# Last expert layer of an eight-core kernel: the down product as three passes of rounded operands, with its low parts and three units of gate and up low parts made by the Vector engine

## Chip, cores and metric

The kernel runs on all 8 cores of one Trainium2 chip. The metric is the device time of one execution in microseconds, that of the slowest core; the number given is the median of the runs. Each core has TensorE (PE; its weight loads are shown as PEld), VectorE (DVE), ScalarE (ACT), GpSimd (POOL) and the queue SP, which issues the loads. Matmuls write PSUM; everything else lies in SBUF.

## The reference, cut to what matters

Four layers of attention and feed-forward run over x of shape (4, 256, 256); each core computes 128 of the 1024 tokens to the end. Only the last feed-forward part, a mixture of 8 experts of 512 hidden columns with the best two per token, is touched:

```python
hg = jnp.einsum('eih,th->eti', Wg, x_flat)
hu = jnp.einsum('eih,th->eti', Wu, x_flat)
y = jnp.einsum('ehi,eti->eth', Wd, jax.nn.silu(hg) * hu)
return jnp.einsum('eth,te->th', y, cw)
```

All of it is float32. The kernel computes every expert for its 128 tokens and multiplies by cw, which is zero for the experts that were not chosen.

## The kernel before, in words

The five engines run programs of their own, each strictly in the order in which it is written, and meet through counting semaphores. No planner is involved: the order of the work is that of the loops.

A product of float32 operands is made in one of two ways. Either the operands go to TensorE as they are (float32), or each is split into a rounded part (float32r, "hi", one cast) and the rest (operand minus hi, "lo"), and three passes are summed: hi by hi, lo by hi, hi by lo. The earlier expert layers (moe1 to moe3) use three passes for gate and up (L1055) and for down (L1069).

The last layer ("moe4") works in 16 units u of 256 hidden columns, two to an expert. A unit's weights (w for gate and up, 128 x 1024; d for down, 128 x 512) come by one DMA into one of 11 buffers. Per unit, before the change:

- ACT `high_part4(u)` (L764) casts w into gu4_hi, one of 4 slots, once `gate_up4(u - 4)` is through; POOL `low_parts4` (L514) subtracts and writes gu4_lo.
- PE `gate_up4(u)` (L1304): six matmuls of 512 columns (three passes, two halves of the contraction), after the low part.
- ACT silu of gate (L832) into sg4; DVE (L1921) multiplies up, cw and sg4 into h4.
- PE `turn_h4(u)` (L1313): two transposes of h4 into PSUM; ACT (L837) copies them into hT4.
- PE `down4(u)` (L1320): two float32 matmuls, hT4 by d, summed in PSUM bank 7. The profile shows each as two.

PE goes through `gate_up4(u + 2)`, `turn_h4(u)`, `down4(u - 1)` for u from 0; gate_up4 of units 0 and 1 stands ahead of that. ACT goes through silu(u), the copy of h turned (u - 1), `high_part4(u + 4)`. DVE makes h4(u) alone, and once, at u = 2, adds x and xl (L1926), two tiles of SBUF. POOL makes the low parts of units 0 to 3 during the attention before, then an inverse root for the norm, then units 4 to 15 in order. At the end DVE adds the residual (L1929) and SP stores the output.

Of the kernel before, what the change touches and what calls it, by code (L numbers as in the profile page):

```python
# [23 lines left out]
P = 128  # L24
# [117 lines left out]
def build(nc, a, out):  # L142
    ctx = ExitStack()
    with ctx:
        def sb(name, shape, dt=F32):
            return ctx.enter_context(nc.sbuf_tensor(name, shape, dt))
# [72 lines left out]
        rounded = arena("rounded", 41 * 1024, F32R)  # L219
# [15 lines left out]
        hT4 = [small([P, 2, P], at=10 * 1024 if j == 0 else None) for j in range(2)]  # L235
        o3T = [small([P, P]) for _ in range(2)]
# [126 lines left out]
        def _(sp):  # L363
# [46 lines left out]
            for u in range(UNITS):  # L410
                if u == 0:

                    sp.wait_ge(sem("attn2_y_ready"), QUADS)
                elif u == early:
                    sp.wait_ge(sem("down_split"), CHUNKS)
                elif u == before_attn3:
                    sp.wait_ge(sem("attn_o_done"), QUADS + QUADS3)
                elif u >= len(units):
                    sp.wait_ge(sem("down_done"), CHUNKS + u - len(units) + 1)
                sp.dma_start(units[u % len(units)], a["moe4_w"][u]).then_inc(sem(f"unit{u % len(units)}_loaded"), 16)  # L420
# [6 lines left out]
        def _(pool):  # L427
# [79 lines left out]
            inverse_root("ln3")  # L507
            inverse_root("attn3", rstd2)

            def low_parts4(units):  # L510
                for u in units:

                    pool.wait_ge(sem("gu4_hi_made"), u + 1)
                    G.tensor_tensor(gu4_lo[u % SPLIT4], unit_parts(u)[0], gu4_hi[u % SPLIT4].bitcast(F32), ALU.subtract  # L514
                                    ).then_inc(sem("gu4_split"), 1)

            low_parts4(range(SPLIT4))
            inverse_root("moe4", n=1)
            low_parts4(range(SPLIT4, UNITS))


        @block.scalar
        def _(act):
# [233 lines left out]
            split_xT("moe3")  # L757
            moe_silu("moe3")

            def high_part4(u):  # L760
                act.wait_ge(sem(f"unit{u % len(units)}_loaded"), 16 * (u // len(units) + 1))
                if u >= SPLIT4:
                    act.wait_ge(sem("gu_ready"), CHUNKS + u - SPLIT4 + 1)
                A.copy(gu4_hi[u % SPLIT4], unit_parts(u)[0]).then_inc(sem("gu4_hi_made"), 1)  # L764


            act.wait_ge(sem("down_done"), CHUNKS)
            high_part4(0)
            high_part4(1)
            save_x("ln3", 1)  # L770
            A.copy(xl[:, 0, :], ps[:, 0, 0:D]).then_inc(sem("xl_saved"), 1)
            move_xnT("attn3")
# [12 lines left out]
                A.copy(o3T[p % 2], ps[:, 6, 0:P]).then_inc(sem("attn3_oT_ready"), 1)  # L785

            move_keys(0)
            high_part4(2)
            move_keys(1)
            high_part4(3)  # L790
# [36 lines left out]
            for u in range(UNITS + 1):  # L827
                if u < UNITS:
                    act.wait_ge(sem("gu_ready"), CHUNKS + u + 1)
                    if u >= 2:  # L830
                        act.wait_ge(sem("h4_made"), u - 1)
                    A.activation(sg4[u % 2], ps[:, u % SLOT_BANKS4, 0:D], ACT.Silu).then_inc(sem("sg4_ready"), 1)  # L832
                if u >= 1:
                    act.wait_ge(sem("moe4_h_turned"), u)
                    if u >= 3:
                        act.wait_ge(sem("down_done"), CHUNKS + u - 2)
                    A.copy(hT4[(u - 1) % 2].rearrange("p j t -> p (j t)"), ps[:, 3 + (u - 1) % 2, 0:D]  # L837
                           ).then_inc(sem("moe4_hT_ready"), 1)
                if u + SPLIT4 < UNITS:
                    high_part4(u + SPLIT4)  # L840


        @block.tensor
        def _(pe):
# [453 lines left out]
            def gate_up4(u):  # L1298
                if u >= SLOT_BANKS4:
                    pe.wait_ge(sem("h4_made"), u - SLOT_BANKS4 + 1)  # L1300
                pe.wait_ge(sem("gu4_split"), u + 1)
# [38 lines left out]
        def _(dve):  # L1340
# [574 lines left out]
            for u in range(UNITS):
                dve.wait_ge(sem("gu_ready"), CHUNKS + u + 1)
                dve.wait_ge(sem("sg4_ready"), u + 1)
                if u >= 2:
                    dve.wait_ge(sem("moe4_h_turned"), u - 1)
                e = u * 2 * P // F4  # L1920
                V.scalar_tensor_tensor(h4[u % 2], ps[:, u % SLOT_BANKS4, D:2 * D], cw[:, 0, e:e + 1], sg4[u % 2],  # L1921
                                       ALU.mult, ALU.mult).then_inc(sem("h4_made"), 1)
# [112 lines left out]
```

## Time and profile before

| | us |
|---|---|
| median of 3 runs | 325.4 |
| lowest, highest | 324.71, 348.92 |
| profiled execution, its own time | 328.26 |
| its span, slowest core (core 2) | 326.4 |
| spans of the 8 cores | 318.0 to 326.4 |
| busy: PE, DVE, ACT, POOL | 281.0, 197.9, 175.5, 147.1 |

The span runs from the first to the last instruction of the slowest core; the execution's own time is 1.9 us longer. Busy time is summed over the whole span, and matmuls are pipelined, so PE's busy share is no measure of its speed. The last expert layer takes the stretch from 283.7 to 324.3 us of the span. All shapes are partitions x elements.

### The profile page before, as it was taken

How to read it: one execution, taken by the hardware profiler on the slowest of the kernel's cores; microseconds unless marked ns; L12 is line 12 of the kernel's file. 1: busy time of each engine (PE TensorE's matmuls, PEld its weight loads, DVE VectorE, ACT ScalarE, POOL GpSimd, SP SyncE). 2: the span in 40 equal slices, each digit the busy share in tenths (PEclk: the TensorE clock that was granted, in tenths of full speed). 3: DMA queues.
4: the chain of work that ended last, by engine and by line, in shares of the span. 5: the costliest groups of instructions: out<-in, count | busy, mean ns of one | idle time of the engine just before them, and what ended most of it. 6: DMA issues, size and time to landing. Idle time of an engine off the chain costs nothing.

```text
span 326.4 us, 5180 instructions; the slowest of 8 cores (318.0 to 326.4 us)
## 1 busy us (share of the span) xinstructions
PE 281.0 (86%) x1786; PEld 225.8 (69%) x1786; DVE 197.9 (61%) x510; ACT 175.5 (54%) x430; POOL 147.1 (45%) x141
## 2 busy tenths in 40 slices
PE   0186999879987799999979999998788987899996
PEld 0142855869945677865869999985765965478885
DVE  3779667975649988463718556663676774441211
ACT  1576656736314575755673766623633843276551
POOL 2010003568404652323295888832617500079970
PEclk9999799979999989999798999999799995999999
DMA  5999930164940000001063654382035000749300
GB/s 138 251 277 309 299 140 2 48 193 127 253 171 0 0 0 3 2 2 48 2 186 109 187 165 145 97 288 101 2 137 248 2 1 2 276 146 311 137 0 16
DMA packets 13564, 39.36 MB, mean 121 GB/s; under 512 B 2603, under 2 KB 4139, under 8 KB 13323
## 3 DMA queue, kind: packets, MB, share of 16 engines
q1 hardware_dynamic: 13539, 39.04, 38.3%
q8 instruction: 14, 0.23, 0.3%
q14 instruction: 11, 0.09, 0.1%
HBM read 38.90 MB, written 0.13 MB: 120 GB/s over the span
## 4 chain that ended last, share of the span: by engine, by line
PE 65%; DVE 18%; issue 4%; ACT 4%; POOL 4%; DMA 3%; SPq 1%; DVEq 0%
PE ps L1055 14%; PE ps L1069 8%; PE ps L1304 7%; PE ps L1320 4%; PE ps L1146 4%; DMA big<-in_w3T 3%; PE ps L1229 2%; PE ps L1190 2%; PE ps L866 2%; PE ps L1252 2%; PE ps L1217 2%; DVE ps L1739 2%; PE ps L1164 2%; POOL rstd L432 2%; PE ps L896 2%
## 5 line engine op out<-in xcount | busy, mean ns | idle before, releaser
L438 POOL TENSOR_TENSOR rounded<-raw,rounded 128x512 fp32r<-128x512 f32 (+1 forms) x43 | 51.1, 1191 | 42.8 <-ACT rounded L532 42.8
L1055 PE MATMUL ps<-x_hi,rounded 128*128 128x256 f32 x312 | 55.5, 303 | 1.4 <-POOL rounded L438 0.8
L1055 PEld LDWEIGHTS ps<-x_hi,rounded 128*128 128x128 f32 x312 | 46.2, 204 | 2.6 <-DVE x_hi L1394 0.8
L432 POOL TENSOR_TENSOR rstd<-rtmp,neghalf 128x2 f32<-128x2 f32 (+1 forms) x10 | 7.4, 739 | 89.6 <-DVE rtmp L1359 65.8
L1069 PE MATMUL ps<-rounded 128*128 128x256 f32 x258 | 38.5, 290 | 3.7 <-DVE rounded L1708 3.4
L1069 PEld LDWEIGHTS ps<-rounded 128*128 128x128 f32 x258 | 34.3, 195 | 5.2 <-issue 2.7
L675 ACT ACTIVATE big<-ps 128x256 f32<-128x256 f32 x43 | 16.6, 386 | 38.8 <-PE ps L1055 38.8
L444 POOL TENSOR_TENSOR rounded<-raw,rounded 128x256 fp32r<-128x256 f32 x43 | 31.8, 741 | 4.6 <-ACT rounded L538 4.6
L1055 PE MATMUL ps<-x_lo,rounded 128*128 128x256 f32 x156 | 33.0, 294 | 0.0
L1700 DVE TENSOR_TENSOR ps<-ps,big 128x512 f32<-128x512 f32 (+1 forms) x22 | 15.0, 681 | 21.3 <-PE ps L896 11.2
L1055 PEld LDWEIGHTS ps<-x_lo,rounded 128*128 128x128 f32 x156 | 25.9, 204 | 0.1
L859 PE MATMUL ps<-zero,ident 128*128 128x512 bf16 x102 | 25.8, 404 | 0.0
L532 ACT CAST rounded<-raw 128x512 fp32r<-128x512 f32 (+1 forms) x43 | 25.4, 595 | 0.0
L1708 DVE CAST rounded<-ps 128x512 fp32r<-128x512 f32 (+1 forms) x22 | 14.9, 679 | 15.5 <-PE ps L1069 15.1
L514 POOL TENSOR_TENSOR rounded<-big,rounded 128x1024 fp32r<-128x1024 f32 x10 | 23.5, 2377 | 1.2 <-ACT rounded L764 1.2
L1921 DVE SCALAR_TENSOR_TENSOR small<-ps,cw,small 128x256 f32<-128x256 f32 x16 | 7.7, 484 | 26.2 <-ACT small L832 26.2
L1304 PE MATMUL ps<-rounded,x_hi 128*128 128x512 f32 x64 | 22.2, 431 | 0.3 <-DVE x_lo L1399 0.3
L728 ACT ACTIVATE ps<-ps,nmx 128x256 f32<-128x256 f32 x32 | 14.2, 445 | 8.7 <-DVE nmx L1739 8.6
L1146 PE MATMUL ps<-KT_hi,rounded 128*128 128x256 f32 x64 | 14.3, 303 | 5.0 <-DVE big L1808 2.7
L859 PEld LDWEIGHTS ps<-zero,ident 128*128 128x128 bf16 x102 | 10.1, 104 | 12.2 <-issue 2.9
L538 ACT CAST rounded<-raw 128x256 fp32r<-128x256 f32 x43 | 18.1, 420 | 0.0
L1739 DVE CUSTOM_DVE_ANT_0 ps<-ps,out 128x256 f32<-128x256 f32 x32 | 12.8, 454 | 8.1 <-PE ps L1146 8.0
(305 smaller groups left out, 617.7 us busy)
## 6 DMA issues: line engine op xcount, KB each, us to landing
raw<-in_moe_w SPq DMA_DIRECT2D x35, 384.0 KB, 3.9
big<-in_moe_w SPq DMA_DIRECT2D x10, 768.0 KB, 5.8
raw<-in_moe_w SPq DMA_DIRECT2D x6, 768.0 KB, 6.4
big<-in_Wo SPq DMA_DIRECT2D x1, 2048.0 KB, 18.1
raw<-in_moe_w SPq DMA_DIRECT2D x8, 256.0 KB, 2.6
big<-in_WuqT SPq DMA_DIRECT2D x1, 768.0 KB, 13.7
big<-in_w1T SPq DMA_DIRECT2D x1, 704.0 KB, 7.7
big<-in_w3T SPq DMA_DIRECT2D x1, 704.0 KB, 11.4
```

The source lines that it names most:

```text
L438: G.tensor_tensor(gate_lo[n % GATE_SLOTS][:, 0:width], raw[:, n % RAW, 0:width], gate_hi[n % GATE_SLOTS][:, 0:width].bitcast(F32), ALU.sub ...
L444: G.tensor_tensor(down_lo[n % DOWN_SLOTS], raw[:, n % RAW, gate_width(n):chunk_width(n)], down_hi[n % DOWN_SLOTS].bitcast(F32), ALU.subtra ...
L514: G.tensor_tensor(gu4_lo[u % SPLIT4], unit_parts(u)[0], gu4_hi[u % SPLIT4].bitcast(F32), ALU.subtract).then_inc(sem("gu4_split"), 1)
L532: A.copy(gate_hi[n % GATE_SLOTS][:, 0:width], raw[:, n % RAW, 0:width]).then_inc(sem("gate_hi_made"), 1)
L538: A.copy(down_hi[n % DOWN_SLOTS], raw[:, n % RAW, gate_width(n):chunk_width(n)]).then_inc(sem("down_hi_made"), 1)
L675: A.activation(kept_sg[:, c % KEPT, :], ps[:, bank, 0:T], ACT.Silu)
L859: pe.matmul(ps[:, bank, :], ident16[:, :], zero16[:, :], start=True, stop=True)
L1055: ins = pe.matmul(ps[:, c % GU_BANKS, j * T:(j + 1) * T], w[j][:, k, :], v[:, k, :], start=(i == 0), stop=(i == len(passes) - 1))
L1069: ins = pe.matmul(ps[:, 7, t * D:(t + 1) * D], h[i % 2][:, at:at + P], w, start=False, stop=False, skip_group_check=True)
L1146: ins = pe.matmul(o, q[:, (2 * g + h // 2) % 4, h % 2, tt * P:(tt + 1) * P], k[:, :], start=(j == 0), stop=(j == 2))
L1304: ins = pe.matmul(ps[:, u % SLOT_BANKS4, :], v[:, k, 0:P], w[u % SPLIT4][:, k, :], start=(i == 0), stop=(i == len(passes) - 1))
L1739: ins = V.tensor_tensor_reduce(out=score, in0=score, in1=left_out, scale=-scale, scalar=-3.0 * NEG, op0=ALU.add, op1=ALU.min, accum_out=nm ...
```

## The change

The down product of the last layer takes three passes of rounded operands: six matmuls of 256 columns in place of two of float32. For that:

- ACT casts d into d4_hi (3 slots): `high_down4(u)`, for units 0 to 2 during the attention before the layer, ahead of its first move of turned probabilities, and for unit u + 1 at the end of its turn u. The copy of h turned now writes hT4_hi (rounded).
- POOL makes d4_lo for units 0 and 1 ahead of the inverse root. DVE makes it for units 2 to 15 (`low_down4`), 2 slots.
- DVE makes hT4_lo, PSUM minus hT4_hi (`turned_low4`).
- The low parts of gate and up for units 7, 10 and 13 are made by DVE (`low_gate4`), at the end of its turns 4, 7 and 10; POOL makes the other 13.
- The semaphores of the unit loads are counted modulo 7 in place of 11, the arena of rounded tiles grows by 3 KB a partition, and hT4 and o3T move.

```diff
+DOWN4 = 3
+LOW4 = 2
+DVE_LOW4 = (7, 10, 13)
...
-            low_parts4(range(SPLIT4))
+            for u in range(SPLIT4):
+                low_gate4(u)
+            for u in range(LOW4):
+                pool.wait_ge(sem("d4_hi_made"), u + 1)
+                G.tensor_tensor(d4_lo[u], unit_parts(u)[1], d4_hi[u].bitcast(F32), ALU.subtract).then_inc(sem("pool4_low"), 1)
             inverse_root("moe4", n=1)
-            low_parts4(range(SPLIT4, UNITS))
+            for u in range(SPLIT4, UNITS):
+                if u not in DVE_LOW4:
+                    low_gate4(u)
...
+            def high_down4(u):
+                act.wait_ge(sem(f"unit{u % before_attn3}_loaded"), 16 * (u // before_attn3 + 1))
+                if u >= DOWN4:
+                    act.wait_ge(sem("down_done"), CHUNKS + u - DOWN4 + 1)
+                A.copy(d4_hi[u % DOWN4], unit_parts(u)[1]).then_inc(sem("d4_hi_made"), 1)
...
             move_keys(2)
             move_keys(3)
+            for u in range(DOWN4):
+                high_down4(u)
...
                 if u + SPLIT4 < UNITS:
-                    high_part4(u + SPLIT4)
+                    high_gate4(u + SPLIT4)
+                if DOWN4 <= u + 1 < UNITS:
+                    high_down4(u + 1)
...
             def down4(u):
-                _, d = unit_parts(u)
                 pe.wait_ge(sem("moe4_hT_ready"), u + 1)
-                for j in range(2):
-                    ins = pe.matmul(ps[:, 7, 0:D], hT4[u % 2][:, j, :], d[:, j, :], start=False, stop=False,
-                                    skip_group_check=True)
+                if u < LOW4:
+                    pe.wait_ge(sem("pool4_low"), POOL_LOW4.index(("down", u)) + 1)
+                else:
+                    pe.wait_ge(sem("d4_split"), u - LOW4 + 1)
+                d_hi, d_lo = d4_hi[u % DOWN4], d4_lo[u % LOW4]
+                for v, w in ((hT4_hi, d_hi), (hT4_hi, d_lo), (hT4_lo, d_hi)):
+                    for j in range(2):
+                        ins = pe.matmul(ps[:, 7, 0:D], v[u % 2][:, j, :], w[:, j, :], start=False, stop=False,
+                                        skip_group_check=True)
...
+            def turned_low4(u):
+                dve.wait_ge(sem("moe4_hT_hi"), u + 1)
+                V.tensor_tensor(hT4_lo[u % 2], ps[:, 3 + u % 2, 0:D].rearrange("p (j t) -> p j t", j=2),
+                                hT4_hi[u % 2].bitcast(F32), ALU.subtract).then_inc(sem("moe4_hT_ready"), 1)
+
+            def low_down4(u):
+                dve.wait_ge(sem("d4_hi_made"), u + 1)
+                dve.wait_ge(sem("down_done"), CHUNKS + u - LOW4 + 1)
+                V.tensor_tensor(d4_lo[u % LOW4], unit_parts(u)[1], d4_hi[u % DOWN4].bitcast(F32), ALU.subtract
+                                ).then_inc(sem("d4_split"), 1)
+
+            def low_gate4(u):
+                dve.wait_ge(sem("gu4_hi_made"), u + 1)
+                V.tensor_tensor(gu4_lo[u % SPLIT4], unit_parts(u)[0], gu4_hi[u % SPLIT4].bitcast(F32), ALU.subtract
+                                ).then_inc(sem("dve4_low"), 1)
+
+            for u in range(UNITS + 1):
+                if u < UNITS:
...
+                    V.scalar_tensor_tensor(h4[u % 2], ps[:, u % SLOT_BANKS4, D:2 * D], cw[:, 0, e:e + 1], sg4[u % 2],
+                                           ALU.mult, ALU.mult).then_inc(sem("h4_made"), 1)
+                if u >= 1:
+                    turned_low4(u - 1)
+                if LOW4 <= u < UNITS:
+                    low_down4(u)
+                if u + 3 in DVE_LOW4:
+                    low_gate4(u + 3)
                 if u == 2:
```

## Rows read from the trace of the kernel before

**Rows 1.** Span and mean granted TensorE clock, slowest and fastest core.

```profile
core 2: 326.4 us, clock 0.958
...
core 5: 318.0 us, clock 0.995
```

**Rows 2.** Core 2 by stretch: length, busy PE, PEld, DVE, ACT, POOL, clock, DMA.

```profile
229.00:232.00 3.00, 1.34 (x10) 1.04 (x10) 2.90 (x5) 2.52 (x9) 3.00 (x5) 1.00 0.00 0
232.00:235.00 3.00, 3.00 (x19) 2.85 (x18) 2.26 (x4) 1.25 (x4) 2.16 (x4) 0.60 0.03 5
...
290.90:320.60 29.70, 29.70 (x146) 24.84 (x145) 7.81 (x14) 17.50 (x35) 25.40 (x11) 1.00 0.40 133
```

**Rows 3.** Chain that ended last, last layer: start, length, engine, line, instructions.

```profile
298.64 1.39 PE ps L1304 x6
300.03 0.22 PE ps L1313 x2
300.25 0.86 PE ps L1320 x4
...
322.12 1.74 PE ps L1320 x8
```

**Rows 4.** The same chain in an earlier expert layer: its three-pass down product.

```profile
202.36 0.72 PE ps L1069 x6
```

**Rows 5.** Waits in the last layer: who for whom, us, times, longest.

```profile
DVE small L1921 <- ACT small L832: 26.2, 15, 2.5
```

**Rows 6.** Timeline of ACT in one unit: start, length, instruction.

```profile
297.81 0.37 ACT L837 COPY small<-ps 128x256 f32<-128x256 f32 x1 [0.86 <-PE ps L1313]
298.08 1.05 ACT L764 CAST rounded<-big 128x1024 fp32r<-128x1024 f32 x1
299.03 0.39 ACT L832 ACTIVATE small<-ps 128x256 f32<-128x256 f32 x1
```

**Rows 7.** Timeline of DVE in the last layer.

```profile
290.92 1.98 DVE L1926 TENSOR_TENSOR x_res<-x_res,xl 128x256 f32<-128x256 f32 x1
...
297.04 0.48 DVE L1921 SCALAR_TENSOR_TENSOR small<-ps,cw,small 128x256 f32<-128x256 f32 x1 [1.98 <-ACT small L832]
```

**Rows 8.** Timeline of POOL in the last layer.

```profile
290.22 2.39 POOL L514 TENSOR_TENSOR rounded<-raw,rounded 128x1024 fp32r<-128x1024 f32 x1 [0.62 <-ACT rounded L764]
292.56 2.58 POOL L514 TENSOR_TENSOR rounded<-raw,rounded 128x1024 fp32r<-128x1024 f32 x1
295.11 2.39 POOL L514 TENSOR_TENSOR rounded<-big,rounded 128x1024 fp32r<-128x1024 f32 x1
```

**Rows 9.** Timeline of DVE in the third attention, both engines at work.

```profile
100.35 0.69 DVE L1778 TENSOR_TENSOR rounded<-big,rounded 128x512 fp32r<-128x512 f32 x1
...
101.80 0.94 DVE L1774 TENSOR_TENSOR big<-big 64x512 f32<-64x512 f32 x1
```

**Rows 10.** Timeline of POOL in the same stretch.

```profile
100.68 1.51 POOL L487 TENSOR_TENSOR big<-big,qcos 64x512 f32<-64x512 f32 x1 [8.51 <-ACT big L719]
...
102.15 1.72 POOL L487 TENSOR_TENSOR big<-big,qcos 64x512 f32<-64x512 f32 x1
```

**Rows 11.** Groups by line and shape, DVE: busy, mean ns of one.

```profile
L1872 DVE TENSOR_TENSOR big<-ps,rs 128x1024 f32<-128x1024 f32 x4 | 4.9, 1224 | 0.1
...
L1408 DVE TENSOR_TENSOR xn<-xn,tmp 128x512 f32<-128x512 f32 x1 | 0.7, 693 | 0.0
...
L1710 DVE TENSOR_TENSOR rounded<-ps,rounded 128x256 fp32r<-128x256 f32 x1 | 0.4, 424 | 0.0
```

**Rows 12.** DVE L1710, one input in PSUM and one in SBUF: duration ns min, median, max.

```profile
L1710 DVE TENSOR_TENSOR rounded<-ps,rounded x22: 424/691/692, 70.0 to 241.9; 128x512 fp32r<-128x512 f32 x21, 128x256 fp32r<-128x256 f32 x1
```

**Rows 13.** Groups by line and shape, POOL.

```profile
L499 POOL TENSOR_TENSOR rounded<-big,rounded 128x512 fp32r<-128x512 f32 x6 | 7.5, 1274 | 5.0 <-ACT rounded L701 5.0
L494 POOL TENSOR_TENSOR big<-big 64x512 f32<-64x512 f32 x6 | 7.5, 1266 | 9.7 <-DVE big L1752 9.7
```

**Rows 14.** Timeline of ACT in the last attention.

```profile
261.31 0.59 ACT L804 COPY big<-ps 128x512 f32<-128x512 f32 x1
```

**Rows 15.** Timeline of PE in the last attention.

```profile
263.68 0.66 PE L1267 MATMUL ps<-big 128*32 128x128 f32 x16
```

More of the change, by code:

```diff
@@ L78 @@
 SPLIT4 = 4
+DOWN4 = 3
+LOW4 = 2
+DVE_LOW4 = (7, 10, 13)
 SLOT_BANKS4 = 3
+POOL_LOW4 = [("gate", u) for u in range(SPLIT4)] + [("down", u) for u in range(LOW4)] + [
+    ("gate", u) for u in range(SPLIT4, UNITS) if u not in DVE_LOW4]
 NORM = {n: i for i, n in enumerate(("fp8", "ffn0", "attn1", "moe1", "attn2", "moe2", "moe3", "ln3", "attn3", "moe4"))}
@@ L217, in build @@
         kept_sg, kept_u = big([P, KEPT, T], at=16 * 1024), big([P, KEPT, T])
-        rounded = arena("rounded", 41 * 1024, F32R)
+        rounded = arena("rounded", 44 * 1024, F32R)
         h_hi, h_lo = ([rounded([P, 2 * T]) for _ in range(2)] for _ in range(2))
@@ L234, in build @@
         sg4, h4 = ([small([P, T], at=0 if j == 0 and n == 0 else None) for j in range(2)] for n in range(2))
-        hT4 = [small([P, 2, P], at=10 * 1024 if j == 0 else None) for j in range(2)]
-        o3T = [small([P, P]) for _ in range(2)]
+        o3T = [small([P, P], at=12 * 1024 if j == 0 else None) for j in range(2)]
         k3 = [small([P, S], at=0 if j == 0 else None) for j in range(2)]
@@ L249, in build @@
         gu4_lo = [rounded([P, KD, 512]) for _ in range(SPLIT4)]
+        d4_hi, d4_lo = ([rounded([P, 2, D]) for _ in range(n)] for n in (DOWN4, LOW4))
+        hT4_hi, hT4_lo = ([rounded([P, 2, P]), v[:, :, P:T]] for v in (x_hi, x_lo))
         owner = sb("owner", [P, 32], BF16)
@@ L419, in _ @@
                     sp.wait_ge(sem("down_done"), CHUNKS + u - len(units) + 1)
-                sp.dma_start(units[u % len(units)], a["moe4_w"][u]).then_inc(sem(f"unit{u % len(units)}_loaded"), 16)
+                sp.dma_start(units[u % len(units)], a["moe4_w"][u]).then_inc(sem(f"unit{u % before_attn3}_loaded"), 16)
             sp.wait_ge(sem("out_ready"), 1)
@@ L508, in _ @@
             inverse_root("attn3", rstd2)
[L510 to L515, printed above, removed]
-            low_parts4(range(SPLIT4))
+            def low_gate4(u):
+                pool.wait_ge(sem("gu4_hi_made"), u + 1)
+                G.tensor_tensor(gu4_lo[u % SPLIT4], unit_parts(u)[0], gu4_hi[u % SPLIT4].bitcast(F32), ALU.subtract
+                                ).then_inc(sem("pool4_low"), 1)
+            for u in range(SPLIT4):
[3 more added lines that the diff above has]
+                G.tensor_tensor(d4_lo[u], unit_parts(u)[1], d4_hi[u].bitcast(F32), ALU.subtract).then_inc(sem("pool4_low"), 1)
             inverse_root("moe4", n=1)
-            low_parts4(range(SPLIT4, UNITS))
+            for u in range(SPLIT4, UNITS):
+                if u not in DVE_LOW4:
+                    low_gate4(u)
         @block.scalar
@@ L758, in _, with high_gate4 @@
             moe_silu("moe3")
-            def high_part4(u):
-                act.wait_ge(sem(f"unit{u % len(units)}_loaded"), 16 * (u // len(units) + 1))
+            def high_gate4(u):
+                act.wait_ge(sem(f"unit{u % before_attn3}_loaded"), 16 * (u // before_attn3 + 1))
                 if u >= SPLIT4:
@@ L764, in high_part4 @@
                 A.copy(gu4_hi[u % SPLIT4], unit_parts(u)[0]).then_inc(sem("gu4_hi_made"), 1)
+            def high_down4(u):
+                act.wait_ge(sem(f"unit{u % before_attn3}_loaded"), 16 * (u // before_attn3 + 1))
+                if u >= DOWN4:
+                    act.wait_ge(sem("down_done"), CHUNKS + u - DOWN4 + 1)
+                A.copy(d4_hi[u % DOWN4], unit_parts(u)[1]).then_inc(sem("d4_hi_made"), 1)
             act.wait_ge(sem("down_done"), CHUNKS)
-            high_part4(0)
-            high_part4(1)
+            high_gate4(0)
+            high_gate4(1)
             save_x("ln3", 1)
@@ L787, in _ @@
             move_keys(0)
-            high_part4(2)
+            high_gate4(2)
             move_keys(1)
-            high_part4(3)
+            high_gate4(3)
             def exp3(i):
@@ L836, in _ @@
                         act.wait_ge(sem("down_done"), CHUNKS + u - 2)
-                    A.copy(hT4[(u - 1) % 2].rearrange("p j t -> p (j t)"), ps[:, 3 + (u - 1) % 2, 0:D]
-                           ).then_inc(sem("moe4_hT_ready"), 1)
+                    A.copy(hT4_hi[(u - 1) % 2], ps[:, 3 + (u - 1) % 2, 0:D].rearrange("p (j t) -> p j t", j=2)
+                           ).then_inc(sem("moe4_hT_hi"), 1)
                 if u + SPLIT4 < UNITS:
-                    high_part4(u + SPLIT4)
+                    high_gate4(u + SPLIT4)
+                if DOWN4 <= u + 1 < UNITS:
+                    high_down4(u + 1)
         @block.tensor
@@ L1300, in gate_up4 @@
                     pe.wait_ge(sem("h4_made"), u - SLOT_BANKS4 + 1)
-                pe.wait_ge(sem("gu4_split"), u + 1)
+                if u in DVE_LOW4:
+                    pe.wait_ge(sem("dve4_low"), DVE_LOW4.index(u) + 1)
+                else:
+                    pe.wait_ge(sem("pool4_low"), POOL_LOW4.index(("gate", u)) + 1)
                 passes = [(v, w, k) for v, w in ((x_hi, gu4_hi), (x_lo, gu4_hi), (x_hi, gu4_lo)) for k in range(KD)]
@@ L1914, in _, with low_gate4 @@
             route_top2("moe4", 1)
[L1915 to L1922, printed above, removed]
+            def turned_low4(u):
[7 more added lines that the diff above has]
+                                ).then_inc(sem("d4_split"), 1)
+            def low_gate4(u):
+                dve.wait_ge(sem("gu4_hi_made"), u + 1)
[3 more added lines that the diff above has]
+                if u < UNITS:
+                    dve.wait_ge(sem("gu_ready"), CHUNKS + u + 1)
+                    dve.wait_ge(sem("sg4_ready"), u + 1)
+                    if u >= 2:
+                        dve.wait_ge(sem("moe4_h_turned"), u - 1)
+                    e = u * 2 * P // F4
+                    V.scalar_tensor_tensor(h4[u % 2], ps[:, u % SLOT_BANKS4, D:2 * D], cw[:, 0, e:e + 1], sg4[u % 2],
[6 more added lines that the diff above has]
+                    low_gate4(u + 3)
                 if u == 2:
```

1 line of the change is left out of this document (added).

## The prediction

> **What bounds the kernel now.** I read the spans of the cores first: they differ by 8 us with the clock that each was granted [rows 1], so a few microseconds decide little against that spread, and I argue on core 2 alone, the slowest. Next the chain that ended last. In the last layer it is TensorE without a gap: per unit 1.39 us of gate and up, 0.22 of transposes, 0.86 of the float32 down product [rows 3], together 2.47. The table of stretches agrees: from 290.9 to 320.6 PE is busy throughout at the full clock, POOL for 25.4 of 29.7 us, DVE for 7.8, ACT for 17.5 [rows 2]. So PE bounds the layer, POOL follows at 2.3 to 2.4 us per low part [rows 8], ACT has some room and DVE most: it waits for ACT in 15 of 16 units [rows 5]. h4(5) is made at 297.52 (297.04 + 0.48) [rows 7] and turned at 300.03 [rows 3], 2.5 us of slack.
>
> **The change part by part.**
>
> *PE.* Three passes of two halves are six matmuls of 256 columns. The earlier expert layer runs the same six in 0.72 us [rows 4], against 0.86 now (0.87 in the last, 1.74 for two) [rows 3]. 16 x (0.865 - 0.72) = 2.3 us less. Gate and up and the transposes stay, and the unit falls from 2.47 to 1.39 + 0.22 + 0.72 = 2.33 us. Not more can be won.
>
> *ACT.* The cast of d (128 x 512) comes on top of the silu, the copy and the cast of w. A copy of that size took 0.59 us [rows 14]; in a row the steps take about 0.1 less (the cast of w starts 0.27 after the copy and the silu 0.95 after the cast, against records of 0.37 and 1.05) [rows 6]. So 0.29 + 0.27 + 0.95 + 0.5 = 2.0 us per unit, under 2.33: hidden, but with 0.3 us left.
>
> *During the attention.* Three casts of d, 1.5 us, come ahead of the move of turned probabilities that starts at 261.31 and takes 0.59 [rows 14]. It would end at 263.4; PE uses it at 263.68 [rows 15]. Hidden with 0.3 us to spare, 0 to 0.3 us if the casts are as long as their records. POOL's two low parts of d (1.27 us each [rows 13]) run beside DVE's work, then some 14 us before POOL's step for the norm. Nothing.
>
> *SP and loads.* The same 16 loads with the same waits; only the counters are named otherwise. Buffers are freed by the down products, as before. Nothing.
>
> *The tail.* After the last gate and up, PE has no long work left to hide the new chain. ACT's cast of d for unit 15 waits for down 12 and stands ahead of silu(15): about 0.6 us on the last transposes. The last down product waits for the copy (0.37), DVE's turned low part (0.42 [rows 11]) and about 0.2 of handing over, while the product before it covers 0.72: 0.3. With 0.2 for the same wait one unit earlier, 1.1 us. Bounds 0.3 and 1.5; I take 1.1. Net so far -1.2 us.
>
> *DVE, and what it meets.* Per unit DVE gets the turned low part (0.42, one input in PSUM) and the low part of d (128 x 512, both inputs in SBUF, 0.69 [rows 11]); three times a low part of w (128 x 1024, both in SBUF; 1.22 by the row of that size [rows 11]). Busy time is no trouble: 0.48 + 0.42 + 0.69 = 1.59 a unit, 2.8 in three of them, a mean of 1.9. But the one operation of DVE with both inputs in SBUF in this layer, an addition of 128 x 256, took 1.98 us, where 0.42 is the length of that size [rows 7, 11]. It started at 290.92, POOL had started at 290.22 and ended at 292.6; it ended at 292.90 [rows 7, 8]. So it ran only behind POOL's instruction, and POOL's next took 2.58 in place of 2.39. The third attention shows both directions: the DVE operation at 100.35 was not slowed and POOL's, which began at 100.68, took 1.51 in place of 1.27; the DVE operation at 101.80 took 0.94 in place of 0.69, and POOL's next 1.72 [rows 9, 10, 11, 13]. From these I work out that POOL's reading begins some 0.1 us after its start and ends some 0.14 before its end. Operations with one input in PSUM never show it: 22 of them beside a busy POOL have 0.69 us as their longest [rows 12]. So 18 added operations (14 of d, 3 of w, and the old addition behind them) have to pass between POOL's.
>
> The Trainium skill (SBUF — State Buffer, Who interferes with whom) says the same as a rule: a DVE instruction with two SBUF inputs contends with a GpSimd instruction that reads SBUF, and who comes first holds the read interface for the whole instruction. The trace agrees (1.98 us for a 0.42 us addition), and the rule speaks against this change; without it the sum would stop at -1.2.
>
> What does a wait cost? After turn(u - 1) ends (time 0), PE runs down 0.72, gate and up 1.39, turn 0.22, down 0.72, and at 3.05 wants gate and up of unit u + 3. ACT copies from 0.03, casts w from 0.30 to 1.35 [rows 6], and POOL starts its next low part at 1.43. On DVE the turned low part starts at 0.49, the low part of d at about 0.84 and, if nothing is in its way, the low part of w at 1.46; it is done by 2.7, in time by 0.3. So at each of the three units DVE and POOL ask within 0.1 us of each other.
> - If POOL's is first, DVE reads at 1.43 + 2.39 - 0.14 = 3.68 and is done at 4.9: PE waits 4.9 - 3.05 = 1.9 us.
> - If DVE's is first, PE waits for nothing, and POOL's low part ends 1.1 us later, for a unit that is 2.3 us further on: nothing or little.
>
> Both outcomes three times give 0 and 5.7 us. At u = 2 the addition of x and xl now stands behind a low part of d, which itself waits for POOL (to 292.5, then 0.6). If POOL's next gets in before the addition, h4(3) comes at about 296.1 where PE would turn it at 294.8: 1.3 us, otherwise 0. I take POOL first in all of these: its instruction starts at 1.43 and lies in wait whenever DVE's low part of d was held up even 0.1 us before, and the low part of d is itself often held up. DVE's low parts of d alone cost PE nothing where they wait up to 1 us: of the 2.5 us of slack of h4, 1.1 goes to the two added steps ahead of it and 0.5 to ACT's cast.
>
> The sum: -2.3 + 1.1 + 1.3 + 5.7 = +5.8 us, from 326.4 to 332.2 in the span; put on the median, 325.4 + 5.8 = 331.2, which I round to 331. The profiled execution (328.26) would be 2.9 above that median on its own account, so the profile after may read 334.
>
> **The rivals.**
>
> *Not slower: DVE gets in first.* The low parts of w are asked for 0.03 us after POOL starts but before it reads (1.46 against 1.53). If that holds three times and at the addition, only -1.2 remains: 324.2; with one of the four lost, 325.4 to 326. For it speaks the order above, against it that three different hold-ups shift DVE later and none shifts it earlier. The Trainium skill (SBUF — State Buffer, Who interferes with whom) puts it as "Issue order, not op shape, decides who blocks": by that rule either case may come out.
>
> *Slower by more: the clock falls behind the stalls.* In the earlier expert layer PE was busy for 1.34 of 3 us, and the next 3 us had a clock of 0.60 [rows 2]. Stalls of 1.9 us in a unit of 2.33 are of that kind. 3 us at 0.60 cost 1.2 us; after each of three stalls that makes 3.6, so 334.8. It decides from the point at which PE stands still for about 2 us in one place. Against it: a stall of 1.9 is shorter than what was idle there together, and the layer's other stretches are dense.
>
> *The split is not what it says.* If six matmuls behind float32 transposes cost as much as the four now (0.86), the 2.3 us are not won: 333.5 with the waits, 326.5 without. Rows 4's six stand between float32r products, so this is not excluded.
>
> **How the numbers follow.** POOL first at most of the places (329 to 333): 0.52. DVE first at most (323.5 to 328): 0.28. Clock or longer waits on top (333 to 338): 0.17. Faster than 323.5: 0.03. The range leaves out the last and the top of the third: 324 to 336. A change of 2% is 6.5 us, about what a measurement of this kernel can tell from no change; the PE saving alone caps the gain at 2.3 us. Slower by over 2% (above 331.9) takes the third case and some of the first: 0.32. Faster 0.01, the same 0.67.
>
> **What the profile after would show.** The chain's down product at 0.72 a unit, the line of gate and up at 1.39. DVE's subtractions from SBUF with maxima above 2 us for d and above 3 for w, against 0.69 and 1.22; POOL's low parts at up to 2.9. PE idle about 2 us ahead of gate and up of units 7, 10 and 13, released by DVE, and 1 us ahead of turn(3). ACT idle little. I would be wrong if DVE's subtractions of w last 1.2 us, if PE has no gap there, or if ACT's casts are what PE waits for.

## The result, and the profile after

The changed kernel takes 336.73 us, median of 5 runs (335.8 to 339.27), against 325.4 us before. Two of the 5 runs before, 348.92 and 351.54 us, were disturbed on one die and are left out of the ratio. The ratio is 1.035, 95% interval 1.031 to 1.039: slower by 11.3 us, where 5.8 were forecast. The time lies above the top of the range, 336.

The page and the cores of the profile after (its execution took 339.27 us):

```profile
span 337.4 us, 5335 instructions; the slowest of 8 cores (329.7 to 337.4 us)
PE 282.0 (84%) x1818; PEld 226.0 (67%) x1818; DVE 227.7 (67%) x543; ACT 184.2 (55%) x446; POOL 145.6 (43%) x140
```

```profile
core 0: 337.4 us, clock 0.953
core 1: 329.7 us, clock 0.990
core 2: 331.2 us, clock 0.979
```

DVE's busy time grew by 29.8 us (from 197.9), though what was added would be 20 us at the lengths that the prediction gave (14 x 0.69 + 3 x 1.22 + 16 x 0.42). PE's busy time says little here, as it goes with the clock of the core: from before to after it went from 281.0 to 274.6 us on core 2 and from 272.9 to 282.0 on core 0. The last layer starts where it did: first gate and up at a median of 278.6 us over the cores before and 278.7 after. From there to the end of the span it took 42.6 to 44.4 us before and takes 52.5 us on cores 1, 2 and 6, 54 on 3, 4 and 5, 56.4 on 0 and 7. So all is lost in this layer. "Layer" below is this length: the core's span less the start of its first gate and up. I read core 2, at 52.5 us one of those that lost least to the clock; it is compared with core 2 before, 42.6 us.

Its PE timeline, only the pieces with idle time ahead (in brackets, with what ended it), from the fourth transposes to gate and up of 13:

```profile
291.27 0.44 PE L1336 MATMUL ps<-ident,small 128*128 128x128 f32 x2 [1.46 <-DVE small L1966]
...
296.94 0.70 PE L1327 MATMUL ps<-rounded,x_hi 128*128 128x512 f32 x2 [2.05 <-DVE rounded L1956]
...
308.96 0.70 PE L1327 MATMUL ps<-rounded,x_hi 128*128 128x512 f32 x2 [0.20 <-POOL rounded L518]
...
315.87 0.89 PE L1327 MATMUL ps<-rounded,x_hi 128*128 128x512 f32 x2 [4.37 <-DVE rounded L1956]
```

These are turn(3), gate and up of 7, of 11 and of 13; unit 10 has no gap. The engine that they wait for, DVE on core 2 (L1951 low part of d, L1956 low part of w, L1977 the addition, L1966 h4, L1945 the turned low part), answering to [rows 7]:

```profile
286.22 1.94 DVE L1951 TENSOR_TENSOR rounded<-big,rounded 128x512 fp32r<-128x512 f32 x1
288.09 2.61 DVE L1977 TENSOR_TENSOR x_res<-x_res,xl 128x256 f32<-128x256 f32 x1
290.74 0.48 DVE L1966 SCALAR_TENSOR_TENSOR small<-ps,cw,small 128x256 f32<-128x256 f32 x1
...
293.39 3.40 DVE L1956 TENSOR_TENSOR rounded<-big,rounded 128x1024 fp32r<-128x1024 f32 x1
...
301.92 0.69 DVE L1951 TENSOR_TENSOR rounded<-big,rounded 128x512 fp32r<-128x512 f32 x1
302.53 1.22 DVE L1956 TENSOR_TENSOR rounded<-big,rounded 128x1024 fp32r<-128x1024 f32 x1
303.66 0.48 DVE L1966 SCALAR_TENSOR_TENSOR small<-ps,cw,small 128x256 f32<-128x256 f32 x1
...
304.39 2.18 DVE L1951 TENSOR_TENSOR rounded<-big,rounded 128x512 fp32r<-128x512 f32 x1
306.49 0.47 DVE L1966 SCALAR_TENSOR_TENSOR small<-ps,cw,small 128x256 f32<-128x256 f32 x1
...
307.22 2.15 DVE L1951 TENSOR_TENSOR rounded<-big,rounded 128x512 fp32r<-128x512 f32 x1
309.30 0.47 DVE L1966 SCALAR_TENSOR_TENSOR small<-ps,cw,small 128x256 f32<-128x256 f32 x1
...
310.02 2.42 DVE L1951 TENSOR_TENSOR rounded<-big,rounded 128x512 fp32r<-128x512 f32 x1
312.37 3.36 DVE L1956 TENSOR_TENSOR rounded<-big,rounded 128x1024 fp32r<-128x1024 f32 x1
```

And POOL on core 2, answering to [rows 8]:

```profile
293.15 5.89 POOL L518 TENSOR_TENSOR rounded<-big,rounded 128x1024 fp32r<-128x1024 f32 x2 [2.73 <-ACT rounded L774]
302.53 6.29 POOL L518 TENSOR_TENSOR rounded<-big,rounded 128x1024 fp32r<-128x1024 f32 x2 [3.49 <-ACT rounded L774]
...
312.23 2.42 POOL L518 TENSOR_TENSOR rounded<-raw,rounded 128x1024 fp32r<-128x1024 f32 x1 [0.33 <-ACT rounded L774]
```

At 293.39 and 312.37 DVE asks 0.24 and 0.14 us after POOL has started and waits for the whole instruction: 3.40 and 3.36 us in place of 1.22. At 302.53 both start together, with DVE just coming from its low part of d (301.92); DVE gets in and takes 1.22, and the two of POOL take 6.29 us, where two that meet nothing take 4.8 (psum_input below). What the prediction did not have lies between 303.66 and 312.37: three low parts of d in a row wait for POOL, each turn of DVE takes 2.8 us (303.66, 306.49, 309.30), and PE needs 2.33. DVE falls back 0.5 us a turn, and then the low part of w waits once more on top.

The clock, by stretches of core 2 and then of core 0 (length, busy PE, PEld, DVE, ACT, POOL, clock, DMA):

```profile
309.00:316.00 7.00, 2.63 (x15) 2.16 (x16) 7.00 (x6) 3.35 (x7) 4.82 (x2) 1.00 0.00 0
316.00:319.00 3.00, 3.00 (x10) 2.39 (x11) 1.45 (x4) 0.07 (x1) 0.00 (x0) 0.54 0.00 0
```

```profile
281.90:285.30 3.40, 3.40 (x10) 2.56 (x8) 1.13 (x5) 2.49 (x3) 0.57 (x1) 0.50 1.01 404
...
300.80:306.60 5.80, 5.77 (x24) 4.97 (x25) 4.58 (x7) 2.23 (x5) 2.13 (x1) 0.71 0.68 194
...
321.30:326.50 5.20, 5.16 (x17) 4.36 (x18) 2.49 (x6) 0.84 (x2) 0.00 (x0) 0.53 0.00 0
```

At the long gap ahead of unit 13, on all eight cores, and behind the gap of unit 7 on cores 0, 4 and 7, the clock falls to 1.2 GHz, the lower of its two levels, for some microseconds. Behind the gap of 1.5 us ahead of turn(3) it falls on no core. The first line of core 0 is another fall, at the start of the layer. Cores 0, 3, 5 and 7 have it, and before the change cores 0 and 1 had it too (core 0 before):

```profile
278.50:281.90 3.40, 3.40 (x9) 2.63 (x9) 1.14 (x5) 2.59 (x3) 0.40 (x1) 0.50 1.00 268
```

It costs some 1.5 us and is not the change's. So of the 3.9 us that cores 0 and 7 lose beyond the best, about 2.4 belong to the gaps.

The chain on core 2 gives the prices, answering to [rows 3]:

```profile
296.94 1.62 PE ps L1327 x6
...
299.49 1.38 PE ps L1327 x6
300.88 0.23 PE ps L1336 x2
...
315.87 2.60 PE ps L1327 x6
318.47 0.43 PE ps L1336 x2
318.90 1.09 PE ps L1348 x6
```

The sum on core 2: the down products -2.4 (16 x (0.865 - 0.715)); gaps 1.46 + 2.05 + 0.20 + 4.37 = 8.1; the first work behind a gap takes some 0.2 longer (gate and up of 7 and of 11 1.62 and 1.61 for 1.39, and turn(3)), 0.7; the lower clock (2.60 - 1.39) + (0.43 - 0.22) + (1.09 - 0.72) = 1.8, with the 0.2 of unit 13 in it; the tail 1.35 (4.90 us from the end of the last gate and up to that of the last product, 4.13 before, though four down products had become 0.6 shorter). Together 9.5; measured 52.5 - 42.6 = 9.9. The median time rose by more, 11.3, as it goes by the slowest core, which has the falls of the clock on top.

### The profile page after: what moved, and what is told of

Same layout as the page of the kernel before. It is cut to its first block, busy times and chain, and to the rows that moved or that the text cites. A ratio compares the mean times of both kernels' runs of the same rounds, so it can differ in the third digit from the quotient of the medians.

```text
span 337.4 us, 5335 instructions; the slowest of 8 cores (329.7 to 337.4 us)
## 1 busy us (share of the span) xinstructions
PE 282.0 (84%) x1818; PEld 226.0 (67%) x1818; DVE 227.7 (67%) x543; ACT 184.2 (55%) x446; POOL 145.6 (43%) x140
## 4 chain that ended last, share of the span: by engine, by line
PE 54%; DVE 22%; ACT 7%; issue 6%; POOL 5%; DMA 4%; SPq 1%; DVEq 0%; ACTq 0%
PE ps L1075 13%; PE ps L1089 7%; PE ps L1327 6%; PE ps L1166 4%; DMA big<-in_w3T 3%; DVE ps L1767 2%; PE ps L1210 2%; PE ps L1348 2%; POOL rounded L518 2%; DVE rounded L1956 2%; PE ps L886 2%; PE ps L1249 2%; POOL rstd L438 2%; PE ps L916 2%; POOL rounded L444 2%
## 5 line engine op out<-in xcount | busy, mean ns | idle before, releaser
L1075 PE MATMUL ps<-x_hi,rounded 128*128 128x256 f32 x312 | 53.4, 294 | 2.1 <-POOL rounded L444 1.5
L1075 PEld LDWEIGHTS ps<-x_hi,rounded 128*128 128x128 f32 x312 | 44.3, 196 | 3.5 <-POOL rounded L444 1.3
L1075 PE MATMUL ps<-x_lo,rounded 128*128 128x256 f32 x156 | 32.0, 287 | 0.0
L1327 PE MATMUL ps<-rounded,x_hi 128*128 128x512 f32 x64 | 23.0, 449 | 6.9 <-DVE rounded L1956 6.4
L1075 PEld LDWEIGHTS ps<-x_lo,rounded 128*128 128x128 f32 x156 | 24.8, 195 | 0.1
L518 POOL TENSOR_TENSOR rounded<-big,rounded 128x1024 fp32r<-128x1024 f32 x7 | 19.2, 2766 | 9.0 <-ACT rounded L774 9.0
L1166 PE MATMUL ps<-KT_hi,rounded 128*128 128x256 f32 x64 | 16.0, 329 | 6.4 <-DVE big L1836 4.0
L1327 PEld LDWEIGHTS ps<-rounded,x_hi 128*128 128x128 f32 x64 | 12.9, 222 | 9.6 <-issue 7.1
L518 POOL TENSOR_TENSOR rounded<-raw,rounded 128x1024 fp32r<-128x1024 f32 x6 | 14.7, 2463 | 9.0 <-ACT rounded L774 9.0
```

Source lines behind the costliest of these rows:

```text
L1075: ins = pe.matmul(ps[:, c % GU_BANKS, j * T:(j + 1) * T], w[j][:, k, :], v[:, k, :], start=(i == 0), stop=(i == len(passes) - 1))
L1166: ins = pe.matmul(o, q[:, (2 * g + h // 2) % 4, h % 2, tt * P:(tt + 1) * P], k[:, :], start=(j == 0), stop=(j == 2))
```

## The experiments

Theory A: a DVE instruction with two inputs in SBUF has to wait for a POOL instruction that reads SBUF, and this makes the gaps. Rival B: DVE's queue is simply too full, or badly ordered. Later came C, in two forms (the total of SBUF work of both engines sets the loss; or DVE falls behind in every turn in which it waits), and D (the two share the way evenly). "Changed" is the kernel after. The ratio is to the kernel before on the same chip, with its 95% interval; the layer is that of the cores with the least clock lost. psum_input, no_pool, pe_only and pool_writes leave out part of the computation.

| kernel | us | ratio | layer |
|---|---|---|---|
| before | 325.4 | | 42.6 to 42.8 |
| changed | 336.73 | 1.035 (1.031 to 1.039) | 52.5 |
| psum_input | 323.73 | 0.994 (0.991 to 0.998) | 41.9 |
| no_pool | 325.72 | 0.999 (0.995 to 1.004) | 41.8 |
| pe_only | 324.37 | 0.996 (0.993 to 1.000) | 41.5 |
| add_early | 338.43 | 1.041 (1.033 to 1.049) | 54.7 |
| pool_gates | 330.4 | 1.015 (1.009 to 1.020) | 47.8 |
| dve_gates | 327.49 | 1.006 (1.002 to 1.009) | 43.9 |
| gate_first | 331.47 | 1.016 (1.011 to 1.021) | 49.1 |
| pool_quarters | 328.69 | 1.010 (1.005 to 1.016) | 46.2 |
| pool_writes | 325.84 | 1.001 (0.996 to 1.005) | 41.8 |
| filled_gaps | 333.88 | 1.026 (1.018 to 1.034) | 50.9 |
| shared_parts | 324.85 | 0.996 (0.993 to 1.000) | 41.5 |

In every kernel, before included, some cores have the fall of the clock at the start of the layer, worth 1.5 to 1.6 us; it is common to all and I leave it.

**The second input from PSUM.**

```diff
-  V.tensor_tensor(d4_lo[u % LOW4], unit_parts(u)[1], d4_hi[u % DOWN4].bitcast(F32), ALU.subtract
+  V.tensor_tensor(d4_lo[u % LOW4], unit_parts(u)[1], ps[:, 5, :].rearrange("p (j d) -> p j d", j=2), ALU.subtract
...
-  V.tensor_tensor(gu4_lo[u % SPLIT4], unit_parts(u)[0], gu4_hi[u % SPLIT4].bitcast(F32), ALU.subtract
+  V.tensor_tensor(gu4_lo[u % SPLIT4], unit_parts(u)[0], ps[:, 5:7, :], ALU.subtract
```

> The changed kernel, but DVE's subtractions for the low parts of d (units 2 to 15) and of w (units 7, 10, 13) take their second input from PSUM instead of the rounded tile in SBUF: same size, same order, same waits. What they write is not the low part, so that part of the computation is changed. Theory A (two SBUF inputs have to pass between POOL's instructions): the subtractions last 0.69 and 1.22 us at most, only the addition of x and xl still waits; the layer (first gate and up to the end, on a core with an undisturbed clock) falls from 52.5 to 42 to 43.5 us, the time to 324 to 328. Rival B (DVE's queue is simply too full or badly ordered): nothing changes, 52.5 and 336.

The second input of two instructions moved the time by 13 us. DVE on core 1, beside a busy POOL (second fence):

```profile
290.53 1.21 DVE L1956 TENSOR_TENSOR rounded<-big,ps 128x1024 fp32r<-128x1024 f32 x1
...
292.38 0.67 DVE L1951 TENSOR_TENSOR rounded<-raw,ps 128x512 fp32r<-128x512 f32 x1
```

```profile
290.53 4.79 POOL L518 TENSOR_TENSOR rounded<-big,rounded 128x1024 fp32r<-128x1024 f32 x2 [1.27 <-ACT rounded L774]
```

The low part of d at 292.38 starts in the middle of a POOL instruction and takes 0.67 us. Over the eight cores 64 of them start so and last 0.67 to 0.69, where the 40 that start so in the changed kernel last 1.93 to 2.43. The three of w all start with POOL's instruction, as that of unit 10 did in the changed kernel (1.22), so their 1.21 us alone decide nothing; POOL's side does: its two take 4.79 us, not 6.29. B has fallen: size, order and semaphores are those of the changed kernel. The time is 0.3 us under what A had given, the layer 0.1.

**Without POOL.** POOL's loop from unit 4 on is left out, and PE waits for the high part of those units instead.

```diff
-            for u in range(SPLIT4, UNITS):
-                if u not in DVE_LOW4:
-                    low_gate4(u)
```

> The changed kernel, but POOL makes no low parts of w from unit 4 on (gate and up of those units read what lies in the slot, so that part is changed); DVE's work and inputs are as in the changed kernel. Theory A: the subtractions of DVE last 0.69 and 1.22 us, the addition 0.42, no gaps of PE ahead of units 7 and 13; layer 41 to 42.5 us, time 323 to 326. Rival B: DVE's own work costs the same with or without POOL, the layer stays above 50 us and the time above 333.

The other side of the pair gives the same layer, 41.8. On the slowest core the addition takes 419 ns, d 688, w 1218 on average, all with two inputs in SBUF. The time, 325.72, lies in the range that A gave.

**PE's part alone.**

```diff
-                for v, w in ((hT4_hi, d_hi), (hT4_hi, d_lo), (hT4_lo, d_hi)):
+                for v, w in ((hT4_hi, d_hi), (hT4_hi, d_hi), (hT4_hi, d_hi)):
```

(and, not shown here, with DVE's low parts gone and DVE_LOW4 empty)

> Three passes of the down product on PE, with the casts of d and of the turned h on ACT, but all three with the high parts, and no low parts of d and of turned h anywhere on DVE; POOL makes all low parts of w as in the kernel before. Left out: the low parts of the down product. It prices PE's part alone. My sum: the down product takes 0.72 us a unit in place of 0.86; but then POOL's 2.35 to 2.4 us per unit sets the pace, so the layer falls from 42.7 only to 41.3 to 42.2 us, time 324 to 325.5. Rival: beside float32 transposes the six matmuls take 0.86 as well, layer 42.7 to 43.3, time 325.4 to 326.

The chain on core 3:

```profile
293.55 0.71 PE ps L1345 x6
```

0.71 us beside float32 transposes too: the saving of 0.15 a unit is real, and the rival that the split is no faster has fallen. The layer is 41.5, 1.1 us shorter and not 2.4: later units wait a little for POOL (gate and up up to 1.46 on core 3), and a longer tail takes back some.

**The addition ahead of the loop.**

```diff
...
+            ch.do(V.tensor_tensor(x[:, 0, :], x[:, 0, :], xl[:, 0, :], ALU.add))
+            ch.sync()
             for u in range(UNITS + 1):
...
-                if u == 2:
...
```

> The changed kernel with the addition of x and xl ahead of DVE's loop of units, where POOL has nothing to do. Theory A: the addition lasts 0.42 in place of 2.61 us, PE's wait of 1.5 us ahead of its fourth transposes goes; what follows is shifted by it, so the low parts of w for 7, 10 and 13 may win or lose their turn anew: layer 49 to 52.5, time 332 to 336. Rival C (the waits are set by the total of POOL's and DVE's SBUF work, so that what is won early is lost later): layer 52.5, time 336.

Both missed. The layer is longer, 54.7 to 56.9 us over the cores against 52.5 to 56.4; the intervals of the times overlap, so by time alone it is only not faster. The addition takes 0.43 us and PE's gap ahead of turn(3) is gone, but the gap ahead of unit 7 grew from 2.0 to 4.7 on every core. Core 0:

```profile
285.45 1.94 DVE L1951 TENSOR_TENSOR rounded<-big,rounded 128x512 fp32r<-128x512 f32 x1
288.04 2.17 DVE L1951 TENSOR_TENSOR rounded<-raw,rounded 128x512 fp32r<-128x512 f32 x1
290.86 2.75 DVE L1951 TENSOR_TENSOR rounded<-raw,rounded 128x512 fp32r<-128x512 f32 x1
293.53 3.36 DVE L1956 TENSOR_TENSOR rounded<-big,rounded 128x1024 fp32r<-128x1024 f32 x1
```

It is the pattern that stood ahead of unit 13: three low parts of d wait, then that of w. So a gap of 4.3 to 4.7 us isn't one lost turn but four waits in a row. In the changed kernel the wait at the addition had shifted DVE's next two low parts of d to where POOL waited for its input: they take 0.68 us each, at 291.47 and 292.79 on core 2.

**All of w on POOL; all of w on DVE; w ahead of d.**

```diff
-DVE_LOW4 = (7, 10, 13)
+DVE_LOW4 = ()                            # pool_gates
+DVE_LOW4 = tuple(range(SPLIT4, UNITS))   # dve_gates
```

> The changed kernel with no unit of w on DVE: POOL makes the low parts of w of all units, DVE only those of d and of the turned h. Theory A: no stacked wait is left (low part of d, then low part of w), so PE's gaps of 2 and 4.5 us ahead of units 7 and 13 go; instead POOL is the pace where DVE's 0.6 us lies between its instructions, 2.8 to 2.95 us a unit against 2.33: 12 units, 2 to 5 us. Layer 45 to 48 us, time 328 to 331. Rival B (POOL was relieved of three units because it was late, and would be later without): layer above 52.5, time above 336.

> The changed kernel with units 4 to 15 of w all on DVE, POOL idle in the layer. Theory A: no instruction of DVE waits for POOL; DVE's own 0.40 + 0.33 + 0.60 + 1.13 = 2.46 us a unit is the pace, the same as the 2.47 of the kernel before: layer 42.5 to 44, time 325 to 327. Rival B (DVE's load is what costs; here it has four times as many low parts of w): layer well above 52.5, time above 336.

```diff
+                if u + 3 in DVE_LOW4:
+                    low_gate4(u + 3)
                 if LOW4 <= u < UNITS:
                     low_down4(u)
-                if u + 3 in DVE_LOW4:
-                    low_gate4(u + 3)
```

> The changed kernel with the low part of w ahead of that of d in DVE's turns 4, 7 and 10. Theory A with the order of asking: the low part of w asks 0.6 us earlier, more often before POOL's next instruction, and is not behind a wait of the low part of d in its own turn; a wait of one POOL instruction (2.2 us) can still hit it, a stack of two not. Gaps of PE ahead of 7 and 13 at most 2 us together with 1.5 for the addition: layer 45.5 to 50, time 329 to 333. Rival C (DVE falls behind by 0.5 us in each turn in which it waits, whatever the order): the low part of w comes only 0.6 us earlier, layer 51 to 52.5, time 335.

pool_gates on core 0, two turns of DVE:

```profile
299.86 2.15 DVE L1951 TENSOR_TENSOR rounded<-raw,rounded 128x512 fp32r<-128x512 f32 x1
301.93 0.47 DVE L1966 SCALAR_TENSOR_TENSOR small<-ps,cw,small 128x256 f32<-128x256 f32 x1
...
302.66 2.15 DVE L1951 TENSOR_TENSOR rounded<-big,rounded 128x512 fp32r<-128x512 f32 x1
```

A turn is 2.80 us (302.66 - 299.86), and three instructions of POOL beside it take 8.33, 2.78 each: DVE and POOL run in lockstep, each waiting for the other, and this is the pace in place of PE's 2.33; the layer is 47.8. To give three units of w to DVE made the layer 4.7 us longer than to give it none. To give it all twelve, with 12 + 14 subtractions of DVE, comes to 43.9: B is out by this too, since DVE has most to do there. The time, 327.49, is 0.5 above what I had given. In gate_first w takes 1.21 us in all three cases, so it matters which of the two asks first, and the gaps that are left are shorter ones ahead of the transposes (core 7, waits of PE in total, times, longest):

```profile
PE ps L1336 <- DVE small L1966: 4.9, 5, 1.5
```

Asking 0.6 us earlier gained the layer 3.4 us, some 1.8 of it the fall of the clock behind the long gap. But d now waits behind w and POOL, 2.90 us each time, and this part of the loss is as C has it.

**POOL in quarters, POOL writing only.**

```diff
+                    for q in range(4):
+                        lo, w, hi = (v.rearrange("p k f -> p (k f)")[:, 256 * q:256 * q + 256] for v in ...
+                        ins = G.tensor_tensor(lo, w, hi, ALU.subtract)                       # pool_quarters
...
+                    G.memset(gu4_lo[u % SPLIT4].rearrange("p k f -> p (k f)").bitcast(F32), 0.0)   # pool_writes
```

> The changed kernel, with each low part of w that POOL makes cut into four instructions of 256 columns (0.74 us each by the earlier layers, 2.8 us together in place of 2.39). Theory A (a DVE instruction waits for the end of the POOL instruction that is reading): the subtractions of DVE wait 0.6 us at most, so d lasts at most 1.3 and w at most 1.9 us, and no wait stacks: the gaps of PE ahead of units 7 and 13 go, the layer falls to 42 to 46 us, time 325 to 329. Rival D (the two share the way evenly, or DVE waits for POOL's whole low part of a unit): the same total of reading or more, layer 52.5 or above, time 336 or above.

> The changed kernel, with POOL filling its low parts of w (units 4 on, but 7, 10 and 13) with zeros in place of subtracting: it writes the same tiles and reads nothing; the low part of those units is left out of the computation. DVE's work and inputs are as in the changed kernel. If only POOL's reading stands in DVE's way, the subtractions last 0.69 and 1.22 us even where they overlap a fill; if its writing does too, those that overlap last up to the length of a fill (about 1 us) longer. Either way layer 41.8 to 44, time 323 to 328.

Quarters (duration ns min, median, max), then fills (core 4):

```profile
L1956 DVE TENSOR_TENSOR rounded<-big,rounded x8: 795/962/1205, 287.3 to 316.2; 128x512 fp32r<-128x512 f32 x8
...
L1961 DVE TENSOR_TENSOR rounded<-big,rounded x3: 1756/1757/1761, 293.4 to 309.2; 128x1024 fp32r<-128x1024 f32 x3
```

```profile
293.30 0.96 POOL L531 MEMSET rounded<- 128x1024 f32 x1 [3.70 <-ACT rounded L776]
...
293.32 1.22 DVE L1958 TENSOR_TENSOR rounded<-big,rounded 128x1024 fp32r<-128x1024 f32 x1
```

With POOL's instructions of 0.74 us the wait is at most 0.54 us for either size (1.205 - 0.69; 1.76 - 1.22): it is the rest of one POOL instruction, as A has it and D has not. The layer is 46.2, 0.2 above what I gave, since POOL's pieces now take 0.90 and 1.00 us on average and PE waits for POOL (3.1 us in five places). Beside fills nothing waits: in all 24 cases of the eight cores the low part of w starts 0.02 us behind a fill and takes 1.22 us, and the fill 0.95 or 0.96. Had writing shut one of them out, one of the two would be longer. So it takes a reading POOL.

**The gaps filled.**

```diff
+                for _ in range({7: 8, 13: 18}.get(u, 0)):
+                    pe.matmul(ps[:, 6, :], ident16[:, :], zero16[:, :], start=True, stop=True)
                 if u in DVE_LOW4:
                     pe.wait_ge(sem("dve4_low"), DVE_LOW4.index(u) + 1)
```

> The changed kernel; ahead of the waits for the low parts of units 7 and 13 PE multiplies zeros into an unused bank, 8 and 18 products of 512 columns (0.21 us each at full clock, 1.7 and 3.8 us, less than the gaps of 2.0 and 4.3 us on all cores). The waits stay as they are, only the idle time is filled. If the clock falls because PE stands idle there, the stretches at 1.2 GHz behind the two gaps go: 52.5 us on the best cores falls to 50.7, those of 54 to 56.4 us come down to the same 50.7 to 52.5, time 333 to 335. If the fall has another cause, cores stay spread from 52.5 to 56.4 and the time at 336 to 337.

The layer is 50.9 us on six cores and 52.4 on the two that have the fall at the start of the layer; behind the filled gaps no core falls. DVE waits as before (w 2664 ns on average). So the clock falling behind idle time made 1.6 us on the best cores (52.5 to 50.9) and 4.0 on the worst (56.4 to 52.4).

**A version without the meeting.** DVE makes 768 columns of each w, POOL the last 256 and only behind DVE's part, when DVE works from PSUM. The addition stands ahead of the loop and the last cast of d behind its silu:

```diff
+                pool.wait_ge(sem("dve4_low"), u - SPLIT4 + 1)
+                ... [:, PART4:] ...
+                G.tensor_tensor(lo, w, hi, ALU.subtract).then_inc(sem("pool4_low"), 1)
...
+                if u + 4 in DVE_LOW4:        # now all of 4 to 15, PART4 = 768 columns each
+                    low_gate4(u + 4)
```

> A version that keeps the two engines out of each other's way: DVE makes 768 of the 1024 columns of the low part of w for each of the units 4 to 15, one unit earlier in its order than the changed kernel; POOL makes the other 256 and starts behind DVE's part, so that it reads while DVE works from PSUM (h4 and the turned low part, 0.73 us). The addition of x and xl stands ahead of the loop; the cast of d for the last unit stands behind its silu. Theory A: DVE 0.40 + 0.33 + 0.60 + 0.85 = 2.18 us a unit, waits under 0.2, PE at 2.33 is the pace: layer 40.8 to 42, time 323 to 325. Rival: POOL's part is started late by its semaphore and meets DVE's low part of d after all, up to 0.7 us a unit: layer 44 to 48, time 328 to 331.

DVE and POOL on core 6:

```profile
296.24 0.95 DVE L1960 TENSOR_TENSOR rounded<-big,rounded 128x768 fp32r<-128x768 f32 x1
297.11 0.47 DVE L1973 SCALAR_TENSOR_TENSOR small<-ps,cw,small 128x256 f32<-128x256 f32 x1
297.51 0.41 DVE L1947 TENSOR_TENSOR rounded<-ps,rounded 128x256 fp32r<-128x256 f32 x1
297.84 0.72 DVE L1953 TENSOR_TENSOR rounded<-big,rounded 128x512 fp32r<-128x512 f32 x1
```

```profile
297.27 0.74 POOL L532 TENSOR_TENSOR rounded<-big,rounded 128x256 fp32r<-128x256 f32 x1 [1.50 <-DVE rounded L1960]
```

POOL's piece fits behind the two instructions that read PSUM, and the next low part of d is 0.03 us longer. The layer is 41.5, the shortest of the complete ones; 324.85 us, ratio 0.9964 (0.9930 to 0.9998), which is no more than level with the kernel before and beats the changed one by 12 us. Its 41.5 is not the meeting's worth alone, as the last cast and DVE's order moved too.

## Why the prediction was wrong

The direction held, and the wait for POOL's instruction was its cause. The amount did not hold: the layer on core 2 lost 9.5 us by the sum above, where the prediction had 5.8, and the time fell 0.7 us outside the range.

The steps that failed:

- *The clock, put at nothing.* I made it a rival with 0.17 and took the gaps as too short for it; it is the largest term that was missing, 1.8 us on the best cores. Cores 0, 4 and 7 lost 1.6 to 2.4 more to it at the gaps. filled_gaps takes it away and leaves 333.88, 2.9 us less.
- *The turns as independent, each starting on time.* The prediction had PE wait 1.9 us at each of three places where POOL comes first, and the low parts of d cost PE nothing. The first was right once (2.05, unit 7), unit 10 cost 0.20 (ahead of unit 11), unit 13 cost 4.37. The runs show that with POOL nearly always at work each turn of DVE takes 2.8 us against PE's 2.33 (pool_gates: 2.80), so DVE enters the turn of unit 13 late and waits there for POOL twice, 2.42 and 3.36. The slack of 1 us that I gave to d was spent over three turns. All gaps came to 8.1 us in place of 7.0, not so far off in sum, by luck.
- *Not foreseen:* 0.7 us for the first work behind each gap.

The other terms:

- *PE's saving*: right. 0.71 to 0.73 us for the six matmuls, 2.4 us in all; pe_only shows the same length without the waits.
- *The attention, the loads, ACT*: right, nothing. The layer starts when it did, and PE waits for ACT nowhere in it.
- *The tail*: 1.35 for 1.1.
- *Without meetings, -1.2*: the three kernels without them (psum_input, no_pool, pool_writes) have a layer shorter by 0.8 to 0.9.
- *The addition, 1.3*: 1.46.
- *The wait for POOL's instruction*: right. psum_input and no_pool take it away from either side. The section of the Trainium skill that I weighed (SBUF — State Buffer, Who interferes with whom) has it for a GpSimd instruction that reads SBUF, "not with one that only writes it", and pool_writes agrees, 1.22 us beside a fill. Its rule on issue order, read as the rival, fits unit 10 (1.22 us, both started at 302.53) and gate_first, where DVE asks earlier.
- *DVE's time per unit*: the mean comes to 1.8 us, not 1.9, which changes nothing.

Open: where exactly the turn is decided when both ask together. In the changed kernel, add_early and filled_gaps, on all cores, the low part of w starts within 0.01 us of POOL's instruction 24 times and gets in each time (1.22 us); it starts 0.07 to 0.25 us behind it 40 times and waits each time (3.36 to 3.41 us). So the 0.1 us that the prediction gave POOL before its reading begins was too much. The forecast order, DVE 0.03 us behind POOL, lies between the two, and no trace has it.

## What to carry to other kernels

Before giving DVE work that reads two tiles from SBUF beside a busy POOL, count every turn with the wait in it, and compare that with the pace of the engine that bounds. Here that is 0.73 us for DVE's two instructions that read PSUM and 2.1 for the low part of d when it waits: 2.8 against 2.33 would have said at once that DVE falls behind. If it does, three ways helped here: one input from PSUM (41.9 us for the layer, in a kernel that does not compute the low parts), short POOL instructions (46.2, still above the 42.6 before), or a POOL that starts only when DVE turns to PSUM (41.5, complete). And price the clock with the gaps: a stall of 2.0 us cost 1.6 us more on core 4, where the clock fell behind it, and one of 4.4 us cost 1.8 on core 2.

## What the runs showed of the hardware

- One input in PSUM instead of SBUF took a 128x512 subtraction of DVE that starts in the middle of POOL's from 1.93 to 2.43 us down to 0.67 to 0.69, and POOL's two beside a low part of w from 6.29 to 4.79. Beside a POOL that only writes, neither is longer (1.22 and 0.96).
- Started within 0.01 us of POOL's, DVE's instruction got in (24 of 24); started 0.07 us behind or more, it waited for all of POOL's (40 of 40).
- Removing a wait made the layer longer (add_early, 54.7 to 56.9 against 52.5 to 56.4): with it, DVE and POOL had been apart for two turns.
- The gaps are the same on all eight cores to 0.05 us (2.04 or 2.05 and 4.32 to 4.37), though the cores enter the layer up to 5.9 us apart; only the clock differs between them.
- The clock fell behind the gap of 2.0 us on three cores of eight, behind that of 4.4 on all, behind that of 1.5 on none.
